# Zero-tile multiplies in TensorE's waits, and newly planned piece sequences, in a delta-rule and local-attention megakernel

## The chip, the cores and the metric

The kernel runs as one program on the 8 NeuronCores of one Trainium2 chip, which are two dies of four cores. No core sends data to another: each computes its own share of the output from its own inputs. The metric is the device time in microseconds (us) of the slowest core. Three runs of the kernel before took 537.13, 586.98 and 536.58 us, median 537.13 us.

## The reference

The input is x of shape (2, 2048, 256), all in 32-bit floats. Two sublayers follow each other, each with a residual and a layer norm. The first is a gated delta rule with 4 heads of 64, in chunks; the second is two layers of attention over windows of 128 tokens (the window itself and the one before it, 8 heads of 64) with a gated MLP. Cut to what matters:

```python
q, k, v = (silu(short_conv(x @ W, conv)) for W, conv in ...)        # q and k get a second silu
beta, gamma, mix = sigmoid(x @ Wb), sigmoid(x @ Wdec), sigmoid(silu(short_conv(x @ Wmix, conv_mix)) + mix_bias)
o_d = delta_rule_chunkwise(l2norm(q), l2norm(k), v * beta, beta)    # a triangular inverse per chunk, a state S carried on
o   = rms_norm((1 - mix) * o_d + mix * ema(v, gamma)) @ Wo
x   = layernorm(x + o)
for l in range(2):
    q, k, v = shift_token(x) @ wqkv[l]                              # q, k: l2 norm, scales, rotary
    x = x + softmax(local scores) @ v @ wo[l]
    h = layernorm(shift_token(x)) @ w1[l] + b1[l]
    x = x + (a * gelu(g)) @ w2[l] + b2[l]                           # a, g: the halves of h
x = layernorm(x_before_sublayer + x)
```

## The kernel before

Each core serves one of the 2 sequences and writes 4 of its 16 windows of 128 tokens (`OWN`). The delta rule carries a state through all windows, so each core runs it over the whole sequence, in 8 pairs of windows (`PAIRS`); the two attention layers run over the last 7 windows and fewer (`KEPT`).

The work is cut into stages, each a Python generator that emits one piece of instructions for one engine between two `yield`s. For the delta rule these are `projections` (letter P: `project`, L470 to 479, with the heads' products in L510 and L513), `averages` (A), `products` (M: the turns of `turn`, L525, and the key products, L562), `doublings` (D) and `end` (E). `doublings` inverts the triangular chunk matrices in 5 levels per pair; on TensorE each level has two halves, L581 with L585, and L593, and between the two ScalarE copies two banks (a_TG in L1045, a_G in L1047), after which VectorE subtracts (L851). `end` carries the state: a chain of products (L616, L626, L634, L654) with VectorE and ScalarE steps between each two. For the attention layers the stages are `front` (f: the projections L1530 and the turns L1515 and L1541), `attention` (a: scores L1564, turns of the probabilities L1576, values L1591 and L1603), `mlp` (m: output projection L1618, the turns L1626, L1634 and L1642 for the token shift and the norm, hidden products L1654 and L1657, down product L1666) and `closing` (o).

All engines run their pieces in an order that was worked out ahead of time and stands in the file as strings, one per engine (`ORDER_PE`, `ORDER_DVE`, `ORDER_ACT`, `ORDER_POOL`, from L339). `run` (L450) walks such a string and takes the next piece of the stage that each letter names. An engine's queue is in order, so a piece that waits holds up all behind it. What a piece needs is guarded by semaphores: a `Signal` counts an event, and a `Ring` (L74) hands out PSUM banks in turn and knows which reads of a bank's earlier use must be over (`last_read`). `prod` is the ring of the three banks a_turned for the delta rule's products; `f0` and `h1` are rings of one bank each in the attention layers. SyncE's loads and stores have an order of their own.

At the start TensorE multiplies a tile of zeros, `warm`, 8 times (`WARM`, L468), before the first weights have landed. Here are the ring's rule for a bank and the walk through a string:

```python
def last_read(self, *use):
    i = self.at[use] - len(self.banks)
    return [signal(*event) for signal, event in (self.readers(self.uses[i]) if i >= 0 else ()) if event in signal.value]
...
for letter in order:
    next(pieces[letter], None)
```

Of the kernel before, what the change touches and what calls it, by code (L numbers as in the profile page):

```python
# [101 lines left out]
def layers(nc, outer, t, a, out):  # L102
# [5 lines left out]
    with ExitStack() as ctx:  # L108
        ffn_weights(nc, outer, t)
        core = ExitStack()  # L110
        front = ExitStack()
# [236 lines left out]
        ORDER_DVE = (
            "AAAAMAAAAMAAAAAAAAAMMAPMAMAMAMMAAAAAAAAADDAMAAAMADMDMMDAMAMEDADAAMAAMAADADDADAAADAMEEMMADEMDAEMAMAAE"
            "AEAEEEDDEEAAEAEADAMAEEDADEAMADMAMEDMEEDMDAMMEADEEADAAAADEAAEEAAEDEEAEEEMEDAADMMADDEMEEMDAMADMDEEEMAE"  # L350
            "ADAAEEAAEDEEAEAADMMEEEDAAMAEDEMMEMAMDMAMADDAEMADAAAMAEAMEDEEMMEAEAEEEEEDDEDAAAEMEDEDAAAEDEMMDEAEMDEE"
            "EMMMEEDAMAEAAEADEAEAMAMMADMEDEAEMDAADAEEDEMMDMEEDMEEMMEDEMDEEEEMDMEMMEEDfDffDEDEDEEEDEEDEffffEffEDaa"
            "EEEaffffafafEaEEaaaaaEEEEaEEEfEffffEaaEfEaEaaamamamamamffafafmafmaafmmaamamaammaafafamfffamfaamaaaam"
            "aamamamafmffaffaafmaaamamaaaffmafmammamafaffamaafmfaafamaammammamafaafafmaffmafaamaammamamamafaaffmf"
            "afaamfamaaamaaammmaamafmfafaffaamfamamaaomammaamamafaaaafffmfamfmaomamamamamaaaaaamammommmmmmmmo"
        )
        ORDER_ACT = (
            "PPAPAPAAPAAPAAPPMAMPMPPAMAPAPAPMMAMMAMPMAPADDMPMDDMPAAADDAMPAMMDMDAMAMMPPDADPDAEDADMEPPMDDPMPEAEAMAD"
            "AMEDAMAMEDDPMDEDMAAMPEDDAMEDMPEMPMDEDAEMEADDAPAMEDDAPADMEDEAAMMMAPEDMDDMEDMPDEAEEDDPAADEDMAMPDDAMEMA"
            "EPMMAMPDAAEDDPEMPDMMDEAEAADDMMEAEMEMMDDEAPMMADDPAPDEPDEDAAEEDDEMDDEMDMEDAAEMADMDAMMAMAAEDMMEAADDEEDD"  # L360
            "MEDDEMDMDEMEDDMMMDMEMMEfDDfEEDDEfDDEffDDfEfDDEfffffafaEDfEafEfEafffEEfEfEaaaffafmffafmfmaaffafmffaaf"
            "fmamaffafffaamffaaamffmfffaaffmaffafamfmaaffmffaffaamfmaaffmfffafaamfmaaffffafmaamffaammffffaafmafaa"
            "fmmffafamfaaammammm"
        )
# [1826 lines left out]
```

## Time and profile before

| what | value |
|---|---|
| median of the runs | 537.13 us |
| the profiled execution's own time | 537.14 us |
| its span on the slowest core (core 1), first to last instruction | 535.2 us |
| spans of the 8 cores | 527.9 to 535.2 us |
| mean granted TensorE clock of the cores | 0.964 to 0.980 |
| busy on core 1: TensorE, its weight loads, VectorE, ScalarE, GpSimd | 474.4, 351.4, 370.3, 312.0, 245.4 us |

A busy share says how long an engine had an instruction in work; for TensorE that includes instructions that run at a lower clock. [...] In the rows a multiply of 32-bit floats appears as two records, so 8 multiplies of the program are a row of x16, while the order of the instructions counts 8. Time between the span and the execution's own time (1.9 us) lies outside the first and last instruction.

### The profile page before, as it was taken

The page shows a single profiled execution, that of the slowest core. Times are in us where ns is not written, and L with a number is a line of the kernel's source. Part 1 is how long each engine was busy: PE and PEld are TensorE (multiplying, and loading weights), DVE is VectorE, ACT ScalarE, POOL GpSimd, SP SyncE. Part 2 cuts the span into 40 slices and gives each one's busy share as a digit, 9 for nine tenths or more (in the row PEclk, how much of TensorE's full clock was granted, in tenths as well). Part 3 has the DMA queues.
Part 4 walks back from the last instruction along what each step waited for, and adds up shares of the span by engine and source line. Part 5 has one row for each costly group of instructions (what it writes and reads, how often), then busy time and mean ns, then how long its engine had stood idle before and what let it go on. Part 6 is the DMA issues. An engine that isn't in the chain of part 4 may idle for free.

```text
span 535.2 us, 14989 instructions; the slowest of 8 cores (527.9 to 535.2 us)
## 1 busy us (share of the span) xinstructions
PE 474.4 (89%) x5611; PEld 351.4 (66%) x5611; DVE 370.3 (69%) x1037; ACT 312.0 (58%) x810; POOL 245.4 (46%) x337
## 2 busy tenths in 40 slices
PE   7898999989988867888888898999999999999964
PEld 6776676766766655654565576776777766867853
DVE  2758668796897689655678657777678687594532
ACT  1776877869896394534553356656556555655401
POOL 1227444464553346657659342463455353454121
PEclk9889999999998599999999899999999999999888
DMA  7773000000000002100000800000000000000000
GB/s 154 165 191 114 29 2 2 2 2 2 2 3 1 4 1 67 41 9 2 2 2 1 322 2 1 2 1 1 3 2 0 4 1 2 1 10 4 11 10 10
DMA packets 18266, 15.87 MB, mean 30 GB/s; under 512 B 9150, under 2 KB 17044, under 8 KB 18196
## 3 DMA queue, kind: packets, MB, share of 16 engines
q1 hardware_dynamic: 17108, 14.65, 9.8%
q8 instruction: 45, 0.74, 0.6%
q10 hardware_dynamic: 1088, 0.27, 0.3%
q14 instruction: 25, 0.20, 0.1%
...
## 4 chain that ended last, share of the span: by engine, by line
PE 33%; issue 12%; POOL 8%; DVE 5%; ACT 2%; POOLq 0%; DVEq 0%; ACTq 0%
PE a_projected L1530 8%; PE a_Q L1654 4%; PE a_Q L1666 4%; PE a_Z L1654 3%; POOL f_rc L2029 2%; PE a_turned L1564 2%; PE a_Q L1618 2%; PE a_turned L1576 2%; PE a_Q L1591 2%; POOL f_qk L2035 1%; PE a_Q L1603 1%; PE a_projected L1541 1%; PE a_Z L1657 1%; POOL a_rn L1131 1%; POOL a_ro L1166 1%
## 5 line engine op out<-in xcount | busy, mean ns | idle before, releaser
L1940 ACT ACTIVATE f_E<-f_masked,f_nmax 128x192 f32<-128x192 f32 (+1 forms) x88 | 38.9, 444 | 15.8 <-DVE f_nmax L1751 15.6
L479 PE MATMUL a_projected<-a_xT,a_wA 128*128 128x256 f32 x160 | 44.4, 419 | 2.3 <-DMA a_wA<-in_Wk_dram 2.2
L1530 PE MATMUL a_projected<-r_wqkv,f_xT 128*128 128x512 f32 x80 | 40.4, 632 | 2.5 <-ACT f_xT L1896 2.5
L2024 POOL TENSOR_TENSOR f_rn<-f_rf,r_nhalf 128x8 f32<-128x8 f32 x24 | 40.2, 1673 | 2.0
L2029 POOL TENSOR_TENSOR f_rc<-f_rc,f_rs 128x512 f32<-128x512 f32 x24 | 30.4, 1268 | 14.2 <-DVE f_rs L1737 13.9
L479 PEld LDWEIGHTS a_projected<-a_xT,a_wA 128*128 128x128 f32 x160 | 30.9, 206 | 8.2 <-DMA a_xT<-in_xT_dram 2.4
L1751 DVE CUSTOM_DVE_ANT_0 f_masked<-r_mask,a_turned 128x192 f32<-128x192 f32 (+1 forms) x88 | 27.1, 349 | 13.0 <-PE a_turned L1564 12.8
L1045 ACT ACTIVATE a_TG<-a_Q 128x512 f32<-128x512 f32 x40 | 24.0, 600 | 18.0 <-PE a_Q L585 17.4
L1904 ACT ACTIVATE f_sq<-a_projected 128x512 f32<-128x512 f32 (+1 forms) x24 | 14.3, 597 | 32.8 <-PE a_projected L1530 27.0
L1530 PE MATMUL a_projected<-f_wqkv,f_xT 128*128 128x512 f32 (+1 forms) x68 | 32.3, 597 | 0.1
L593 PE MATMUL a_Q<-a_TG 128*64 128x128 f32 x160 | 26.7, 292 | 6.2 <-ACT a_G L1047 5.5
L1764 DVE TENSOR_SCALAR f_E<-f_E,f_rsum 128x192 f32<-128x192 f32 (+1 forms) x88 | 29.6, 378 | 1.6
L2022 POOL TENSOR_SCALAR f_rf<-f_ss 128x8 f32<-128x8 f32 x24 | 6.1, 256 | 51.5 <-DVE f_ss L1713 51.3
L593 PE MATMUL a_Q<-a_G,a_TG 128*64 128x128 f32 x160 | 27.2, 295 | 0.0
L1770 DVE COPY f_ET<-a_turned 128x384 f32<-128x384 f32 (+1 forms) x44 | 22.5, 511 | 6.5 <-PE a_turned L1576 6.2
L1823 DVE SCALAR_TENSOR_TENSOR f_uT<-a_Z,r_bias,f_gel 128x128 f32<-128x128 f32 (+1 forms) x50 | 14.4, 338 | 18.0 <-PE a_Z L1654 9.4
L593 PEld LDWEIGHTS a_Q<-a_TG 128*64 128x64 f32 x160 | 17.4, 142 | 13.9 <-ACT a_TG L1045 9.4
L2041 POOL TENSOR_SCALAR f_ve<-f_mv 128x1 f32<-128x1 f32 x10 | 2.3, 229 | 51.9 <-DVE f_mv L1797 51.8
L2035 POOL TENSOR_TENSOR f_qk<-f_rc,f_rn 128x512 f32<-128x512 f32 x24 | 25.6, 1066 | 0.9
L1960 ACT ACTIVATE f_gel<-a_Q,r_bias 128x128 f32<-128x128 f32 (+1 forms) x50 | 14.8, 363 | 16.8 <-PE a_Q L1654 16.7
L1530 PEld LDWEIGHTS a_projected<-r_wqkv,f_xT 128*128 128x128 f32 x80 | 14.2, 196 | 14.8 <-issue 10.9
L1576 PE MATMUL a_turned<-r_ident,f_E 128*128 128x128 f32 (+1 forms) x132 | 21.4, 270 | 1.6 <-DVE f_E L1764 1.4
...
## 6 DMA issues: line engine op xcount, KB each, us to landing
...
```

Of the source, the lines that this page charges most:

```text
L479: mm = pe.matmul(proj.bank(w, x)[:, f * T2:(f + 1) * T2], tile[:, k, :], xT[:, k, tokens], start=(k == 0), stop=(k == 1))
L593: mm = pe.matmul(second[half(e), of_pair(b)], TG[:, b * P + e * HP:b * P + (e + 1) * HP], G[:, of_pair(b)], start=True, stop=True)
L1045: act.activation(TG[:], Q[0][:], ACT.Copy).then_inc(*TG_ready.by(w, i))
L1530: mm = pe.matmul(bank[rows_in_front(l, w), :], xT[:, k, given_columns(l, w, w * W + 1 - k)], wqkv[l][:, k, part * INNER:(part + 1) * INNER ...
L1576: mm = pe.transpose(T[:, columns(l, w, i * W)], shares[own, i * W:(i + 1) * W], ident[own, own])
L1654: mm = pe.matmul(bank[:, columns(l, w, i * W)], w1[l][:, k, cols], zT[:, k, rows(l, w)], start=(k == 0), stop=(k == 1))
L1751: low = dve.tensor_tensor_reduce(masked[g % 2][own, j, :], mask[own, kind, j, :], S[j][own, (g % 2) * BAND:(g % 2 + 1) * BAND], 1.0, 3e38, ...
L1764: share = dve.tensor_scalar(E[g % 2][own, j, :], E[g % 2][own, j, :], rsum[own, h:h + 1], None, ALU.mult)
L1940: e = act.activation(E[g % 2][own, j, :], masked[g % 2][own, j, :], ACT.Exp, scale=-1.0, bias=nmax[own, h:h + 1], accum_out=psum_e[own, h: ...
L2024: pool.tensor_tensor(rn[:, part, :], rf[:, part, :], nhalf[:, 0:FH], ALU.pow).then_inc(*rn_ready.by(l, w, part))
L2029: pool.tensor_tensor(rc[:, part, :], rc[:, part, :], rs[:, part, :], ALU.add).then_inc(*rot_summed.by(l, w, part))
L2035: pool.tensor_tensor(qk[:, part, :].rearrange("p (h d) -> p h d", h=FH), rc[:, part, :].rearrange("p (h d) -> p h d", h=FH), along(rn[:, p ...
```

## The change

The strings of all four engines are replaced by others (the same letters for VectorE, ScalarE and GpSimd in another order; TensorE's keeps its 613 letters in another order and gets 33 times x and 50 times y in addition). The new letters name `idle_in`: a piece that looks up the ring's next use, waits until the reads of that bank's use before are over, and multiplies the zero tile by itself twice into that bank's first 128 columns; nothing reads the result, as the next use overwrites it. Letter x takes the bank from `prod` while that ring has uses left, then from `f0`; letter y takes it from `h1`. Where the ring has had no use yet, the piece is empty. The zero tile moves from the delta rule's storage to storage that lasts through the kernel (`r_zeros` in place of `a_warm`). Lines of the file move by 6 ahead of `idle_in` and by 20 behind it: L593 becomes L599, L1654 becomes L1674.

```diff
+    def free_for(self, i):
+        before = self.uses[i - len(self.banks):i - len(self.banks) + 1] if i < len(self.uses) else self.uses[-1:]
+        return [signal(*event) for use in before for signal, event in self.readers(use) if event in signal.value]
...
-        warm = sb("warm", [P, P])
+        warm = t["zeros"]
...
-            "ammmmmmmmmmmm"
...
+            "famfmmfmmfamafmaaaaafmmammafamfmamfammaaaafmfmammmaaxymamamaammaaammxmmmxyyxxmmmmxmmmyyyxxyyyxyxx"
...
-        def run(order, projections, averages, products, doublings, end, front, attention, mlp, closing):
+        def run(order, projections, averages, products, doublings, end, front, attention, mlp, closing, idle={}):
...
+            pieces.update(idle)
             for letter in order:
                 next(pieces[letter], None)
...
-            run(ORDER_PE, projections, averages, products, doublings, end, *ffn["tensor"](pe))
+            def idle_in(rings):
+                while True:
+                    ring = next((ring for ring in rings if ring.full.signalled < len(ring.uses)), rings[-1])
+                    i = ring.full.signalled
+                    if i > 0:
+                        for read in ring.free_for(i):
+                            pe.wait_ge(*read)
+                        for _ in range(2):
+                            pe.matmul(ring.banks[i % len(ring.banks)][:, 0:P], warm[:], warm[:], start=True, stop=True)
+                    yield
+
+            IDLE_RINGS = {"x": (prod, ffn["idle"][0]), "y": ffn["idle"][1:]}
+            run(ORDER_PE, projections, averages, products, doublings, end, *ffn["tensor"](pe),
+                {letter: idle_in(rings) for letter, rings in IDLE_RINGS.items()})
```

In the built program 31 of the 83 new letters emit their two multiplies (62 in all); the other 52 stand where their ring has had no use yet. Of the 31 places, 3 stand in the first 39 rows of TensorE's order, none in the stretch after that up to the last pairs of the delta rule, 6 in those pairs, 1 where the first MLP begins, 9 in the last two MLPs, and 12 (24 multiplies) behind the last down product of all.

Three places on TensorE follow, each as it stood before and as it stands now. First, in the last pairs of the delta rule, the turn of the gated output (a_o, L663 or L669), which VectorE and ScalarE deliver and read. Before:

```order
L525 MATMUL a_turned<-r_ident,a_qk 128x128 x4
L663 MATMUL a_Z<-r_ident,a_o 128x128 x2
L673 MATMUL a_Z<-a_woA,a_o3T 128x256 x2
L581 MATMUL a_Q<-r_ident,a_Sx 128x128 x2
L585 MATMUL a_Q<-a_Sx,a_KK 32x32 x16
L525 MATMUL a_turned<-r_ident,a_qk 128x128 x4
L562 MATMUL a_turned<-a_tT 64x64 x2
```

Now:

```order
L692 MATMUL a_turned<-r_zeros 128x128 x2
L587 MATMUL a_Q<-r_ident,a_Sx 128x128 x2
L591 MATMUL a_Q<-a_Sx,a_KK 32x32 x16
L669 MATMUL a_Z<-r_ident,a_o 128x128 x2
L692 MATMUL a_turned<-r_zeros 128x128 x2
L531 MATMUL a_turned<-r_ident,a_qk 128x128 x4
L679 MATMUL a_Z<-a_woA,a_o3T 128x256 x2
L622 MATMUL a_Z<-a_St,a_tT 128x128 x2
L531 MATMUL a_turned<-r_ident,a_qk 128x128 x4
L568 MATMUL a_turned<-a_tT 64x64 x2
```

The level's first half (L587, L591) moved ahead of the turn, and between the turn and the product that needs its copy (L679) there are now a zero-tile piece and the four turns of q and k.

Second, where the first MLP begins: f_yT and f_xT are copied by ScalarE, and L1530 (now L1550) is the next window's projection, which needs f_xT. Before:

```order
L1541 MATMUL a_projected<-r_ident,f_qk 128x128 x4
L1576 MATMUL a_turned<-r_ident,f_E 128x128 x3
L1626 MATMUL a_Z<-r_ident,f_x 128x64
L1634 MATMUL a_Q<-r_ident,f_yT 128x128
L1515 MATMUL a_projected<-r_ident,r_X 128x128 x2
L1530 MATMUL a_projected<-r_wqkv,f_xT 128x512 x2
L1576 MATMUL a_turned<-r_ident,f_E 128x128 x3
L1642 MATMUL a_Z<-r_ident,f_z 128x64 x2
```

Now:

```order
L1561 MATMUL a_projected<-r_ident,f_qk 128x128 x4
L1646 MATMUL a_Z<-r_ident,f_x 128x64
L1535 MATMUL a_projected<-r_ident,r_X 128x128 x2
L1654 MATMUL a_Q<-r_ident,f_yT 128x128
L1596 MATMUL a_turned<-r_ident,f_E 128x128 x3
L692 MATMUL a_Z<-r_zeros 128x128 x2
L1550 MATMUL a_projected<-r_wqkv,f_xT 128x512 x2
L1662 MATMUL a_Z<-r_ident,f_z 128x64 x2
```

The turn of X (now L1535) moved ahead of the turn back of f_yT, one turn of probabilities (now L1596) moved ahead of the projection, and a zero-tile piece stands right in front of the projection.

Third, the last MLP of all, where TensorE waits for VectorE's sums and norms (f_x, f_z, f_zT, f_uT). Before:

```order
L1666 MATMUL a_Q<-f_w_1,f_uT 128x256 x6
L1618 MATMUL a_Q<-f_wo,f_oT 128x256 x4
L1626 MATMUL a_Z<-r_ident,f_x 128x128
L1634 MATMUL a_Q<-r_ident,f_yT 128x128
L1642 MATMUL a_Z<-r_ident,f_z 128x128 x2
L1654 MATMUL a_Q<-f_zT,f_w_1 128x128 x8
L1654 MATMUL a_Z<-f_zT,f_w_1 128x128 x8
```

Now:

```order
L692 MATMUL a_projected<-r_zeros 128x128 x2
L1638 MATMUL a_Q<-f_wo,f_oT 128x256 x4
L1646 MATMUL a_Z<-r_ident,f_x 128x128
L1654 MATMUL a_Q<-r_ident,f_yT 128x128
L692 MATMUL a_projected<-r_zeros 128x128 x2
L692 MATMUL a_Z<-r_zeros 128x128 x4
L692 MATMUL a_projected<-r_zeros 128x128 x4
L1662 MATMUL a_Z<-r_ident,f_z 128x128 x2
L1674 MATMUL a_Q<-f_zT,f_w_1 128x128 x8
```

Nothing else moved here: a zero-tile piece stands in front of the output projection, and five of them (10 multiplies) between the turn back (L1634, now L1654) and the turn of the norm (L1642, now L1662).

## Rows read from the trace of the kernel before

**Rows 1.** Spans and mean granted clock of cores 1 and 3.

```profile
core 1: 535.2 us, clock 0.964
...
core 3: 532.9 us, clock 0.977
```

**Rows 2.** Core 1 by stretch: us, busy of PE, PEld, DVE, ACT, POOL (instructions), granted clock, DMA share, GB/s.

```profile
71.00:163.00 92.00, 84.09 (x1429) 62.42 (x1428) 75.75 (x161) 76.45 (x200) 43.76 (x66) 1.00 0.01 2
...
191.00:303.00 112.00, 91.54 (x1265) 61.20 (x1265) 80.61 (x222) 58.25 (x157) 67.31 (x93) 0.98 0.12 40
```

**Rows 3.** Core 1, the same columns, stretches with a lowered clock.

```profile
169.00:187.00 18.00, 16.04 (x232) 12.59 (x212) 11.54 (x32) 7.20 (x19) 6.14 (x10) 0.53 0.01 2
...
517.00:521.00 4.00, 3.27 (x15) 3.28 (x16) 0.67 (x2) 0.00 (x0) 0.00 (x0) 0.57 0.00 0
```

**Rows 4.** Core 2, start of TensorE's timeline: start, us, line, operation (records).

```profile
1.04 3.43 PE L468 MATMUL a_Z<-a_warm 128*128 128x128 f32 x16 [1.04 <-DVE a_warm L681]
5.62 3.69 PE L479 MATMUL a_projected<-a_xT,a_wA 128*128 128x256 f32 x16 [1.15 <-DMA a_wA<-in_Wk_dram]
```

**Rows 5.** Core 1, TensorE's timeline in the last MLP, with the wait before in brackets.

```profile
513.84 0.33 PE L1634 MATMUL a_Q<-r_ident,f_yT 128*128 128x128 f32 x1 [0.37 <-ACT f_yT L1952]
516.47 0.44 PE L1642 MATMUL a_Z<-r_ident,f_z 128*128 128x128 f32 x2 [2.30 <-DVE f_z L1805]
517.73 3.59 PE L1654 MATMUL a_Q<-f_zT,f_w 128*128 128x128 f32 x16 [0.82 <-DVE f_zT L1813]
521.15 1.95 PE L1654 MATMUL a_Z<-f_zT,f_w 128*128 128x128 f32 x16
522.94 0.61 PE L1654 MATMUL a_Q<-f_zT,f_w 128*128 128x128 f32 x4
...
526.09 3.02 PE L1666 MATMUL a_Q<-f_w,f_uT 128*128 128x256 f32 x12 [0.55 <-ACT f_gel L1964]
```

**Rows 6.** Core 0: four lines' instructions, ns min/median/max, first and last start.

```profile
L510 PE MATMUL a_projected<-a_xT,a_wmix x16: 379/379/379, 66.0 to 157.9; 128*4 128x256 f32 x16
...
L673 PE MATMUL a_Z<-a_woA,a_o3T x28: 379/379/483, 184.0 to 280.0; 128*128 128x256 f32 x28
...
L1642 PE MATMUL a_Z<-r_ident,f_z x20: 223/273/329, 295.8 to 509.4; 128*128 128x128 f32 x18, 64*128 64x64 f32 x2
...
L1634 PE MATMUL a_Q<-r_ident,f_yT x10: 272/328/328, 290.2 to 506.6; 128*128 128x128 f32 x10
```

**Rows 7.** Core 5: the same for three lines.

```profile
L673 PE MATMUL a_Z<-a_woA,a_o3T x28: 379/379/483, 186.4 to 282.4; 128*128 128x256 f32 x28
...
L1642 PE MATMUL a_Z<-r_ident,f_z x20: 221/273/475, 296.6 to 509.2; 128*128 128x128 f32 x18, 64*128 64x64 f32 x2
...
L1634 PE MATMUL a_Q<-r_ident,f_yT x10: 272/328/329, 292.6 to 506.3; 128*128 128x128 f32 x10
```

**Rows 8.** Core 5 by stretch, columns as in rows 2.

```profile
288.00:502.00 214.00, 204.72 (x1947) 153.08 (x1948) 150.42 (x522) 120.08 (x316) 91.10 (x105) 1.00 0.08 23
```

**Rows 9.** Core 1: the same as rows 6 for two lines.

```profile
L510 PE MATMUL a_projected<-a_xT,a_wmix x16: 379/379/380, 71.0 to 162.9; 128*4 128x256 f32 x16
...
L673 PE MATMUL a_Z<-a_woA,a_o3T x28: 379/379/483, 191.4 to 287.4; 128*128 128x256 f32 x28
```

**Rows 10.** Core 0 by stretch, columns as in rows 2.

```profile
158.00:184.00 26.00, 19.33 (x319) 14.61 (x317) 20.51 (x47) 15.28 (x41) 12.70 (x18) 0.87 0.01 3
292.00:298.00 6.00, 6.00 (x15) 2.66 (x16) 3.16 (x10) 1.27 (x5) 0.50 (x3) 0.72 1.05 392
488.00:496.00 8.00, 7.15 (x46) 6.51 (x48) 5.56 (x24) 4.29 (x13) 1.94 (x2) 0.79 0.05 16
```

**Rows 11.** Core 1, PE's waits: line, releaser, us in total, times, longest.

```profile
PE a_Q L593 <- ACT a_G L1047: 5.5, 9, 1.2
```

**Rows 12.** Core 3: the same as rows 6 for two lines.

```profile
L510 PE MATMUL a_projected<-a_xT,a_wmix x16: 379/379/380, 71.6 to 163.5; 128*4 128x256 f32 x16
...
L673 PE MATMUL a_Z<-a_woA,a_o3T x28: 379/379/483, 190.7 to 286.7; 128*128 128x256 f32 x28
```

More of the change, by code:

```diff
@@ L345, in layers @@
-            "maafmaaafmamamfammfmmfamaffaaaaammamamfamfmmfmamfamaafmaaafmammafamfmamafmmaaaafmfmammmaamamamaammaa"
-            "ammmmmmmmmmmm"
+            "xPxyyPyPyPPPMPyPxxyyPPPyyxxPxxxyyxyxPPyMMPMPPMxMyyPyPPPMyyMPPMyMEPyPPDMyyMxDxyMDPPDMMDPDPMDMDPDMPPDM"
+            "EDyMPDEPDEMDEMPPMMEDEDPEDPDPMPMDMEDEEPDMPEEDEMPDEPEDMEDEMMMDEDEPDPEDMPEDMDEPMDEEDPPMEDEMDEMPEDMEMDED"
+            "PEDEMPDEPEMDEEDMPDMPDEPEDEMMMDEPEDMEMPDDEPDEMPEMDMEDPDMEPDEDEDExEDMEDEEMEEDMDxDyMDMDExDyExMEEEMyMDDE"
+            "MExyEyEDEMEDEDEEDMMDxDMDMDEyMEEDyEDMEyMDEMEExxEfDEfEDEyyDEyyDEfDffDfEfEDEDfDfDEfyEyfaDffEaEaEEfEafEa"
@@ L351, in layers @@
[L351 to L355, printed above, removed]
+            "AAAAAAAAAAAMAMAAAAMMMAMAMAAMAMAAAMAAAAAAADADEMDDMAMDDMAMAAMDAMAAADAAAMAAAADADMDDEAAMAEEDMDMDAAMAMDEA"
@@ new lines, in layers @@
+            "EEAEAAEAEAEEEAEDAMMEEADDAEDAAPMEDEMMEDADAMEMAEEDMEEDAEAAAADAMAEEEEAADEADEDEAMAMEMDMEEADDMDAMAEDEEEAE"
+            "AMAAEEAEDAEEADAEEAMEADAMMAEMEMDMEDAMDAAMDADMAEMAEEDEAEAEEADEAMEMAEAAMAEEDEDDAAEDEEAMDMEEDMEMEDEMEDEM"
+            "AMDMAEEAMAAEAEAEADEAMAMADAAMEEDEADMMDAEDEMMEMDEEDMEEMEMDEMEDEEEMDMDMMEEEfDDffEEDEDEEEDEEffffEfDfDEaE"
+            "aEEaffffaffEEaaaEaaaaEEEEEEEfaEfffEaafEfaEEaaaamaammmfmfaafamfafamfmamaammamamfafaafaamfaaffmamaaama"
+            "maamaamamfffaafaffmmaaamaaaffafamammmamafafffmaaaaffamamaammammamffaamaaffamaafafmaammamamaamafffaam"
@@ L356, in layers @@
+            "fmafaafmaamaaamammaamafmfafafafmfamaamaamammaamamaafaaffafmfafommamamamamamaaaaaamamommmmmmommmo"
         )
         ORDER_ACT = (
[L358 to L361, printed above, removed]
@@ L369, in layers @@
+            "DMAEDEMDfffDfffDEEDffffffDfEEfffffffEEffffEEffmmfffffffmffffffffmffffffffffmfffffffmffffffffmffffffm"
+            "fffffffmfffffffmoomoo"
         )
@@ L1218, in sb @@
         return ctx.enter_context(nc.sbuf_tensor("r_" + name, shape, F32))
-    return {"X": sb("X", [P, KEPT * D]), "ident": sb("ident", [P, P]), "nhalf": sb("nhalf", [P, 8]),
+    return {"X": sb("X", [P, KEPT * D]), "ident": sb("ident", [P, P]), "nhalf": sb("nhalf", [P, 8]), "zeros": sb("zeros", [P, P]),
             "ln": sb("ln", [P, 2, DEPTH, 2]), "bias1": sb("bias1", [P, DEPTH, 2, NU])}
@@ L2099, in on_sync @@
             sp.wait_ge(y_stored[i], 16 * (OWN // 2))
-    return {"tensor": on_tensor, "vector": on_vector, "scalar": on_scalar, "gpsimd": on_gpsimd, "sync": on_sync}
+    return {"idle": (f0, h1), "tensor": on_tensor, "vector": on_vector, "scalar": on_scalar, "gpsimd": on_gpsimd, "sync": on_sync}
 def rope_tables(np):
```

22 lines of the change are left out of this document (10 added, 12 removed).

## The prediction

> **What bounds the kernel now.** I read the spans and clocks of the cores first: the metric is the slowest core, and the reader is to see that core 1 sets it at 535.2 us with a mean granted clock of 0.964, while core 3 at 532.9 us is close behind [rows 1]. The eight spans lie 7.3 us apart though all run the same program, so some of the time is not in the program. Next the busy time by stretch: on core 1 TensorE works 84.09 of the 92 us from 71 to 163, VectorE 75.75 and ScalarE 76.45, so there the engines feed each other in turn and TensorE is nearest to full. From 191 to 303 us, where the delta rule's last pairs run, TensorE works 91.54 of 112 us and so sits idle for 20.5 us [rows 2]. Between 303 and 514 us it is all but full, and no order of pieces gains much there. Then the granted clock in fine stretches: from 169 to 187 us it was 0.53 although TensorE was busy for 16.04 of the 18 us, and from 517 to 521 us 0.57 [rows 3]. [...] That is time which a change to TensorE's activity can reach.
>
> Do multiplies of zeros count as activity? The start tells. On core 2 sixteen records of the zero tile, 128 columns each, took 3.43 us, 0.21 us each; the next sixteen, 256 columns each, took 3.69 us, 0.23 us each. The rate per column doubled, and zeros were all that TensorE had done [rows 4]. So I take it that zero-tile pieces raise and hold the clock like others.
>
> **The change, term by term.** The price first. At the full clock 8 multiplies of 128 columns take 522.94 - 521.15 = 1.79 us, one 0.224, so a zero-tile piece (two) costs 0.45 us [rows 5]. Thirty-one pieces emit something: 19 ahead of the last down product and 12 behind it.
>
> The last MLP (e). The eight multiplies at 517.73 took 3.42 us to the next start, the eight after them 1.79. They stood at the lower level, behind a wait of 2.30 us for VectorE's norm and one of 0.82 us. Five pieces, 2.24 us, now fill the 2.30 us [rows 5]. With the clock kept: -1.6 us, all of it on the path, as TensorE, VectorE and GpSimd work strictly in turn here. Late next is the norm itself: the wait of 2.30 us stays, only filled.
>
> The last MLP but one (d). From the first norm turn to the last turn back core 0 needs 506.6 - 295.8 = 210.8 us [rows 6], core 5 506.3 - 296.6 = 209.7 us [rows 7]. Core 5 kept its clock at 1.00 through that stretch [rows 8], so a fall of the clock there costs 1.1 us. Two pieces stand in the wait now: -1.1 us.
>
> The first MLP (c). From the first output product of the delta rule (L673) to the first norm turn core 0 needs 295.8 - 184.0 = 111.8 us [rows 6], core 5 296.6 - 186.4 = 110.2 us [rows 7], and its clock held. So the fall costs 1.6 us. One turn and one zero-tile piece now stand in front of the projection that waited: -1.6 us.
>
> [...]
>
> The delta rule's last pairs (b). From the last L510 to the first L673 core 1 needs 191.4 - 162.9 = 28.5 us [rows 9], core 0 184.0 - 157.9 = 26.1 us [rows 6]. Core 0's clock of 0.87 over 26 us is 6.8 us at the lower level, against core 1's 16.9 us; its falls at (c) and (d) are in the next two rows, 3.4 us each [rows 10]. So 10.1 us of lower clock cost 2.4 us, 0.24 us each, since TensorE waits a good part of the time there anyway. Six pieces stand in this part now. All of it gone would be worth 2.4 + 6.8 x 0.24 = 4.0 us on core 1, none of it gone 0. I take the middle that a row shows, core 0's: -2.4 us.
>
> The pieces' own cost. The nine in the last two MLPs stand in waits such as the 2.30 us and 0.82 us [rows 5] and cost nothing there; without that cover 9 x 0.45 = 4.0 us. The ten ahead of them are 4.5 us if none falls into a wait, 0 if all do; I take two of ten, +0.9 us, as TensorE's idle share is high where seven of them stand. The bank that a piece waits for is the one that the ring's next use needs, and its readers are several pieces old, so I put that wait at 0; were it as long as the longest wait for a copied bank, 1.2 us [rows 11], ten would cost 12 us. The 12 behind the last down product take 24 x 0.224 = 5.4 us from 526.09 + 3.02 = 529.1, to 534.5 us, inside a span of 535.2 [rows 1, 5]: 0, or +4.2 us if they ran at the lower level.
>
> The new sequences. I counted, in TensorE's string, the pieces that stand in the 87 gaps between one piece of the inversion (letter D) and the next: 30 gaps hold more than before, 29 fewer, and two of 87 are empty before as after. A new order can at best close waits, 7.9 us from 71 to 163 and 20.5 us from 191 to 303 [rows 2], and can open as much. Nothing in the profile gives it a sign; I take 0, and keep a part of both ends for the range.
>
> Sum on core 1: -1.6 - 1.1 - 1.6 - 2.4 + 0.9 = -5.8, so 529.4 us. But the slowest core counts. Core 3 needs 190.7 - 163.5 = 27.2 us for (b) [rows 12], 1.1 us over core 0; with that, d and e, and nothing for c, it comes to 532.9 - 1.1 - 1.1 - 1.6 + 0.9 = 530.0 us. With the 1.94 us that the profiled execution has outside its span (537.14 against 535.2): 532.0 us. That execution stands at the median of the runs, 537.13.
>
> **The rivals.** First, the falls move: which core's clock falls differs (core 5 has no fall from 288 to 502 us, core 0 has two), so a short filling may shift them to other places. Only (e) is then sure: 537.1 - 1.6 = 535.5 us. For it: one place has only 0.45 us of filling. Against it: the waits of the last MLP are filled nearly whole. Chance 0.20.
>
> Second, all the lost clock comes back in full, half of the time at the lower level. Core 1's mean of 0.964 makes 535.2 x 0.036 / 0.5 = 38.5 us low [rows 1], half is 19.3, and 537.1 - 19.3 = 517.8 us. [...] Against it speak the 0.24 us per us of (b); (c) comes near it with 1.6 of 3.4. Chance 0.05.
>
> Third, the sequences close a third of the 20.5 us that TensorE sits idle from 191 to 303 us, on top of the forecast: 532.0 - 6.8 = 525.2 us. For it: turns now stand where the outputs' copies are waited for. Against it: that part is a chain through four engines, which an order can't shorten. Chance 0.11.
>
> Fourth, slower than before: the new order leaves the second half of a level (L593, now L599) uncovered between 71 and 163 us, where no zero-tile piece stands and VectorE and ScalarE are over four fifths busy. Each uncovered copy of a_G costs up to 1.2 us [rows 11]. From the fifth on (5.1 / 1.2) the forecast's gain is gone; ten give 532.0 + 12 = 544.0 us. For it: 71 of the 87 gaps hold other pieces now. Against it: as many gained a piece as lost one. Chance 0.13.
>
> **How the numbers follow.** The forecast, 532.0 us, has the remaining 0.51; its own range is 528 to 535.5. The range of 523.5 to 539 us takes in the first and third rival whole and the fourth up to six waits, and leaves the second and the fourth's far end out. About 2% is what a measurement of this kernel can tell from no change: 526.4 and 547.9 us. Faster by over 2%: the second rival, most of the third and a little of the forecast, 0.15. Slower by over 2% needs 13 such waits: 0.03. Within: 0.82.
>
> **What would show it.** Right: the granted clock is 1.00 from 490 us to the last down product on all cores; the eight first hidden products of the last MLP take 1.8 us on every core; L510 to L673 takes 26 us or less; (c) is 110 us on most cores; the stretch up to L510 is as long as before. Wrong: hidden products of the last MLP still at 3.4 us would fell the reading that zeros count; a stretch from 71 to 163 us that is longer or shorter by 3 us or more would say that the sequences, not the clock, decide; and TensorE idle in front of zero-tile pieces would say that their banks' readers are late.

## The result, and the profile after

The kernel after takes 530.15 us in the median of 4 runs (528.82 to 537.11), beside 537.84 us (4 runs, 536.58 to 586.98) for the kernel before: a ratio of 0.986 with a 95% interval of 0.981 to 0.990. That is a gain of 1.0 to 1.9%, inside the 2% that the prediction took for the edge. The profiled execution of the kernel after was the slowest of the four, 537.11 us, as its cores 0, 4 and 6 lost time in the first 60 us; the other five end between 523.0 and 524.0 us, and the rows below are of core 1, one of these.

The spans and mean granted clocks, as in [rows 1]:

```profile
core 1: 524.0 us, clock 0.984
...
core 4: 535.2 us, clock 0.962
```

Core 1 by stretch (us; busy of PE, PEld, DVE, ACT, POOL with instructions; granted clock; DMA share; GB/s). The first and third answer to [rows 2], the second to the first of [rows 3], the last to the second of [rows 3]; the three between show where the clock is lowered now:

```profile
73.00:165.00 92.00, 84.58 (x1432) 62.58 (x1408) 78.92 (x167) 77.24 (x202) 45.87 (x68) 0.98 0.01 3
165.00:190.00 25.00, 20.22 (x395) 15.51 (x395) 20.76 (x51) 18.24 (x50) 11.94 (x18) 1.00 0.01 3
188.00:300.00 112.00, 96.83 (x1225) 67.26 (x1225) 81.17 (x221) 53.72 (x141) 67.08 (x92) 0.94 0.15 53
137.00:145.00 8.00, 6.51 (x85) 4.97 (x83) 6.22 (x19) 4.29 (x12) 5.45 (x7) 0.79 0.01 2
196.00:206.00 10.00, 8.80 (x115) 7.23 (x116) 6.16 (x16) 2.37 (x7) 2.94 (x4) 0.66 0.21 62
265.00:274.00 9.00, 8.10 (x75) 6.72 (x76) 4.29 (x14) 5.34 (x14) 1.15 (x2) 0.62 0.00 0
490.00:522.00 32.00, 28.99 (x248) 24.91 (x247) 12.27 (x40) 6.86 (x20) 6.90 (x11) 1.00 0.03 10
```

The reader is to see where the clock is 1.00 and where not. From 165 to 190 us, where it had been 0.53 for 18 us, it is now 1.00, and from 490 us to the end as well. But from 188 to 300 us it is 0.94, where it was 0.98 before, and two stretches make that: around 198 to 205 and 266 to 273 us TensorE runs at 0.50 (the whole of the stretch from 267 to 272 us, say), and it is busy for 8.80 of the 10 and 8.10 of the 9 us of the stretches around them. A third, 3.4 us long, lies around 140 us. None of the eight cores had those falls before.

The lower level that the prediction reckons with is 0.50 of the clock that the rows give as 1.00. Core 1 before, columns as above:

```profile
170.00:186.00 16.00, 14.22 (x168) 11.13 (x169) 9.90 (x29) 6.10 (x17) 5.22 (x8) 0.50 0.01 2
...
187.00:190.00 3.00, 1.97 (x49) 1.48 (x25) 2.02 (x5) 2.67 (x7) 1.98 (x5) 1.00 0.03 5
```

With these two, the 18 us at 0.53 [rows 3] hold 18 x 0.47 / 0.5 = 16.9 us at 0.50.

The last MLP on core 1, TensorE's timeline with the wait before in brackets, as in [rows 5]:

```profile
504.85 1.06 PE L692 MATMUL a_Z<-r_zeros 128*128 128x128 f32 x8
505.75 1.06 PE L692 MATMUL a_projected<-r_zeros 128*128 128x128 f32 x8
506.86 0.44 PE L1662 MATMUL a_Z<-r_ident,f_z 128*128 128x128 f32 x2
508.12 2.05 PE L1674 MATMUL a_Q<-f_zT,f_w 128*128 128x128 f32 x16 [0.82 <-DVE f_zT L1833]
510.01 1.95 PE L1674 MATMUL a_Z<-f_zT,f_w 128*128 128x128 f32 x16
...
514.95 3.02 PE L1686 MATMUL a_Q<-f_w,f_uT 128*128 128x256 f32 x12 [0.55 <-ACT f_gel L1984]
...
522.47 1.06 PE L692 MATMUL a_projected<-r_zeros 128*128 128x128 f32 x8
```

The wait of 2.30 us for VectorE's norm has become zero-tile multiplies, and the first eight hidden products take 510.01 - 508.12 = 1.89 us in place of 3.42. The trailing multiplies end at 523.5 us, before the span does (524.0).

Three lines on core 1 with their first and last starts, as in [rows 6], [rows 7] and [rows 9]:

```profile
L516 PE MATMUL a_projected<-a_xT,a_wmix x16: 379/379/379, 68.1 to 160.3; 128*4 128x256 f32 x16
...
L679 PE MATMUL a_Z<-a_woA,a_o3T x28: 379/379/483, 183.3 to 281.6; 128*128 128x256 f32 x28
...
L1662 PE MATMUL a_Z<-r_ident,f_z x20: 222/273/328, 295.0 to 507.0; 128*128 128x128 f32 x18, 64*128 64x64 f32 x2
```

From the last mixing product (L516, before L510) to the first output product (L679, before L673) it is 183.3 - 160.3 = 23.0 us, against 28.5 on the same core before [rows 9]. From there to the first norm turn (L1662, before L1642) it is 295.0 - 183.3 = 111.7 us.

The same four cuts, taken on every core, make a table for all kernels of this study. (a) runs to the last mixing product, (b) to the first output product, (c) to the first norm turn, (d) to the last turn back, (e) to the end of the span; each is the median of 8 cores of one profiled execution, with the lowest and highest where they differ by over 0.5 us. The ratio is to the kernel before on the same chip.

| kernel | us, median of the runs | ratio, 95% interval | (a) | (b) | (c) | (d) | (e) |
|---|---|---|---|---|---|---|---|
| before | 537.84 | | 160.5 (157.2-163.5) | 27.2 (26.0-29.1) | 111.8 (110.1-111.8) | 210.7 (209.7-210.8) | 21.4 |
| after | 530.15 | 0.986 [0.981, 0.990] | 160.2 (158.5-167.9) | 22.9 | 112.4 (111.7-115.3) | 209.2 | 19.8 |
| e1 | 536.39 | 1.000 [0.998, 1.002] | 161.4 (157.6-162.9) | 24.3 (22.9-24.8) | 112.9 (112.2-117.1) | 209.4 (209.2-211.4) | 22.1 (21.7-23.2) |
| e2 | 533.54 | 0.995 [0.993, 0.997] | 160.6 (157.1-163.3) | 28.4 (26.0-29.3) | 111.7 (110.1-111.9) | 209.7 | 19.8 |
| e3 | 530.29 | 0.989 [0.987, 0.992] | 158.5 (157.0-166.7) | 22.9 | 112.3 (108.3-115.3) | 209.2 | 19.8 |
| e4 | 529.21 | 0.986 [0.985, 0.988] | 159.8 (158.0-162.4) | 23.0 (22.9-24.4) | 112.3 (111.7-113.6) | 209.2 | 19.8 |
| e5 | 526.71 | 0.983 [0.978, 0.987] | 159.1 (156.0-163.6) | 22.9 | 108.0 (107.9-111.0) | 209.2 | 19.8 |
| e6 | 526.26 | 0.982 [0.978, 0.985] | 158.0 (156.0-164.4) | 23.0 | 108.0 (107.9-111.1) | 209.2 | 19.8 |
| e7 | 534.55 | 0.997 [0.994, 1.000] | 159.8 (157.5-165.1) | 23.6 (22.9-24.4) | 112.3 (110.7-115.4) | 209.2 | 19.8 (19.7-21.4) |
| e8 | 530.46 | 0.990 [0.987, 0.992] | 159.3 (156.5-163.5) | 22.9 | 112.2 (111.8-112.5) | 209.2 | 19.8 |
| e9 | 532.25 | 0.988 [0.982, 0.994] | 159.6 (157.6-164.4) | 24.7 (24.6-25.2) | 112.1 (111.3-113.0) | 209.7 | 19.7 |
| e10 | 523.39 | 0.972 [0.967, 0.977] | 159.0 (156.7-163.6) | 23.0 | 107.1 | 209.2 | 19.8 |
| e11 | 531.41 | 0.987 [0.982, 0.992] | 160.8 (158.6-163.8) | 23.0 | 112.5 (110.9-115.4) | 209.2 | 19.8 |

So, between these profiled executions, the change won 4.3 us in (b), 1.5 in (d) and 1.6 in (e), and lost 0.6 in (c).

### The profile page after: what moved, and what is told of

The parts are those of the page before. It is cut to its first block, busy times and chain, and to the rows that moved or that the text cites. A ratio compares the mean times of both kernels' runs of the same rounds, so it can differ in the third digit from the quotient of the medians.

```text
span 535.2 us, 15244 instructions; the slowest of 8 cores (523.0 to 535.2 us)
## 1 busy us (share of the span) xinstructions
PE 487.4 (91%) x5735; PEld 364.5 (68%) x5735; DVE 370.1 (69%) x1037; ACT 318.0 (59%) x814; POOL 244.2 (46%) x337
## 4 chain that ended last, share of the span: by engine, by line
PE 31%; issue 15%; POOL 12%; DVE 10%; ACT 5%; POOLq 0%; DVEq 0%; ACTq 0%
PE a_projected L1550 6%; PE a_Z L1674 3%; PE a_Q L1674 3%; POOL f_rc L2049 2%; PE a_Q L1686 2%; POOL f_qk L2055 2%; POOL f_rn L2044 2%; PE a_turned L1584 2%; PE a_projected L1561 1%; PE a_Q L1611 1%; PE a_turned L1596 1%; POOL a_rn L1151 1%; PE a_Q L1638 1%; DVE f_E L1784 1%; PE a_Q L1623 1%
## 5 line engine op out<-in xcount | busy, mean ns | idle before, releaser
L1550 PE MATMUL a_projected<-r_wqkv,f_xT 128*128 128x512 f32 x80 | 40.4, 633 | 1.5 <-ACT f_xT L1916 1.5
L1065 ACT ACTIVATE a_TG<-a_Q 128x512 f32<-128x512 f32 x40 | 23.9, 597 | 29.3 <-PE a_Q L591 29.1
L485 PEld LDWEIGHTS a_projected<-a_xT,a_wA 128*128 128x128 f32 x160 | 29.8, 203 | 8.5 <-DMA a_xT<-in_xT_dram 2.4
L599 PE MATMUL a_Q<-a_TG 128*64 128x128 f32 x160 | 27.7, 300 | 7.7 <-issue 3.7
L1550 PE MATMUL a_projected<-f_wqkv,f_xT 128*128 128x512 f32 (+1 forms) x68 | 32.2, 598 | 0.0
L1784 DVE TENSOR_SCALAR f_E<-f_E,f_rsum 128x192 f32<-128x192 f32 (+1 forms) x88 | 29.1, 372 | 1.6
L599 PE MATMUL a_Q<-a_G,a_TG 128*64 128x128 f32 x160 | 28.5, 305 | 0.0
L599 PEld LDWEIGHTS a_Q<-a_TG 128*64 128x64 f32 x160 | 18.2, 147 | 14.9 <-issue 7.4
L1596 PE MATMUL a_turned<-r_ident,f_E 128*128 128x128 f32 (+1 forms) x132 | 22.3, 279 | 3.7 <-DVE f_E L1784 2.8
L1550 PEld LDWEIGHTS a_projected<-r_wqkv,f_xT 128*128 128x128 f32 x80 | 14.4, 199 | 14.6 <-issue 11.8
```

The costliest lines, as they stand in the source:

```text
L485: mm = pe.matmul(proj.bank(w, x)[:, f * T2:(f + 1) * T2], tile[:, k, :], xT[:, k, tokens], start=(k == 0), stop=(k == 1))
L599: mm = pe.matmul(second[half(e), of_pair(b)], TG[:, b * P + e * HP:b * P + (e + 1) * HP], G[:, of_pair(b)], start=True, stop=True)
L1065: act.activation(TG[:], Q[0][:], ACT.Copy).then_inc(*TG_ready.by(w, i))
L1550: mm = pe.matmul(bank[rows_in_front(l, w), :], xT[:, k, given_columns(l, w, w * W + 1 - k)], wqkv[l][:, k, part * INNER:(part + 1) * INNER ...
L1596: mm = pe.transpose(T[:, columns(l, w, i * W)], shares[own, i * W:(i + 1) * W], ident[own, own])
L1784: share = dve.tensor_scalar(E[g % 2][own, j, :], E[g % 2][own, j, :], rsum[own, h:h + 1], None, ALU.mult)
```

## The experiments

The first question is how much belongs to the zero-tile pieces and how much to the new sequences. The first experiment keeps the sequences and takes the pieces out; the second keeps the old sequences and puts in the pieces of the last two MLPs and the trailing ones.

**e1: the new sequences alone.** All letters x and y removed, as here at the end of TensorE's order:

```diff
-            "famfmmfmmfamafmaaaaafmammafamfmamfammaaaafmfmammmaaxymamamaammaaammxmmmxyyxxmmmmxmmmyyyxxyyyxyxx"
+            "mamaaaaafmaammfammfmmfamafaaaaammamfmafamfmmfmmfamafmaaaaafmammafamfmamfammaaaafmfmammmaamamamaammaa"
+            "ammmmmmmmmmmm"
```

> The new kernel with all 83 letters x and y taken out: the new sequences of all engines alone. Theory A (the clock gives the gain): the stretch from the last mixing product to the first output product of the delta rule goes from the new kernel's 23.0 us back to 26 us or more with a lowered clock there, the last stretch (last turn back to the end) from 19.8 to 21.3 us, and the whole time to about 535 us against 530.2 with the zero tiles. Theory B (the new sequences give it): the first of these stays at 23 us with the clock at 1.00, only the last stretch goes to 21.3 us, and the whole comes to about 532 us.

It took 536.39 us, ratio 1.000: the sequences alone are worth nothing in the sum, 1.4 us worse than theory A's 535. Neither theory has (b) right. The stretches say that this nothing is made of parts: (b) falls from 27.2 to 24.3 us, on one core to 22.9, while (c) grows to as much as 117.1 and (e) to 22.1. Of (e), 23.1 and 23.2 us on cores 0 and 1 are not the sequences' alone, as these two show a granted clock of 0.81 there as well (core 0 from 503 to 507 us), a third level beside 1.00 and 0.50; on the other six it is 21.8 to 22.5. Core 3, the one with 22.9:

```profile
L516 PE MATMUL a_projected<-a_xT,a_wmix x16: 379/379/379, 68.1 to 158.7; 128*4 128x256 f32 x16
...
L679 PE MATMUL a_Z<-a_woA,a_o3T x28: 379/379/483, 181.6 to 283.4; 128*128 128x256 f32 x28
```

By stretch (columns as above), its clock is 1.00 in (b) and low in (c) and at the end:

```profile
158.00:184.00 26.00, 19.66 (x370) 14.41 (x362) 22.22 (x53) 18.98 (x52) 13.35 (x19) 1.00 0.01 3
184.00:303.00 119.00, 101.46 (x1252) 69.36 (x1251) 83.03 (x223) 55.31 (x147) 68.29 (x93) 0.90 0.14 46
495.00:530.00 35.00, 22.82 (x178) 18.80 (x176) 11.30 (x35) 5.67 (x15) 6.90 (x11) 0.85 0.03 12
```

The other seven cores have a fall in (b). So the new order shortens (b) by 3 us in the median without any zero tile, and has lower clocks behind.

**e2: the old sequences with the pieces of the last two MLPs.** All four strings as before, and TensorE's end with the letters; its last line, which breaks elsewhere:

```diff
-            "ammmmmmmmmmmm"
+            "aaammxmmmxyyxxmmmmxmmmyyyxxyyyxyxx"
```

> The sequences of the kernel before on all engines, with the zero-tile pieces of the last two MLPs and those behind the last product alone, at the new kernel's places. Theory A (zero tiles hold the clock): the last stretch is 19.8 us on every core instead of 21.3, the stretch before it 209.2 to 209.7 us instead of 210.8, the rest as in the kernel before; the whole about 535 us, 2.7 us under the kernel before. Rival (the new order ahead of the tail shifts the phase in which the tail starts and that keeps the clock): 21.3 us, and no gain.

533.54 us, 2.8 less than before on that chip (536.33). On all 8 cores (d) is 209.7 to 209.8 and (e) 19.7 to 19.8 us; (b) and (c) are as before. Core 3 shows all four cuts at once, 189.7 - 160.4 = 29.3 us for (b) and 511.1 - 301.4 = 209.7 for (d):

```profile
L516 PE MATMUL a_projected<-a_xT,a_wmix x16: 379/379/380, 68.5 to 160.4; 128*4 128x256 f32 x16
...
L679 PE MATMUL a_Z<-a_woA,a_o3T x28: 379/379/483, 189.7 to 285.8; 128*128 128x256 f32 x28
...
L1662 PE MATMUL a_Z<-r_ident,f_z x20: 222/273/330, 301.4 to 513.9; 128*128 128x128 f32 x18, 64*128 64x64 f32 x2
...
L1654 PE MATMUL a_Q<-r_ident,f_yT x10: 273/328/329, 296.0 to 511.1; 128*128 128x128 f32 x10
```

So terms (d) and (e) of the prediction hold with the old order too: they are the zero tiles' own. For (d) the new order without pieces does as well (209.2 to 209.6 us on six cores of e1); there the pieces were one of two ways.

**e3: no trailing pieces.** The order ends with the last down product:

```diff
-            "famfmmfmmfamafmaaaaafmammafamfmamfammaaaafmfmammmaaxymamamaammaaammxmmmxyyxxmmmmxmmmyyyxxyyyxyxx"
+            "famfmmfmmfamafmaaaaafmammafamfmamfammaaaafmfmammmaaxymamamaammaaammxmmmxyyxxmmmmxmmm"
```

> The new kernel without the 12 pieces (24 multiplies) behind the last down product. Theory: they end 1.6 us ahead of the last store, so the time is the new kernel's within 0.5 us and the last stretch stays at 19.8 us. Rival: TensorE's end is waited for or its multiplies slow the last norm, then the last stretch is shorter by 1 us or more.

530.29 us with (e) at 19.8: the 12 trailing pieces do nothing, neither good nor bad.

**e4 and e11: turns in place of products.** The pieces turn the zero tile three times (e4) or four times (e11) in place of two products:

```diff
-                        for _ in range(2):
-                            pe.matmul(ring.banks[i % len(ring.banks)][:, 0:P], warm[:], warm[:], start=True, stop=True)
+                        for _ in range(3):
+                            pe.transpose(ring.banks[i % len(ring.banks)][:, 0:P], warm[:], ident[:])
```

> The new kernel with three turns (transposes of the zero tile against the identity, about 0.16 us each) in every zero-tile piece in place of two products (0.22 us each): the same time of TensorE, another kind of work. [...]

> Each zero piece is four turns of the zero tile in place of two products (three turns gave 529.2 us, with a fall at 166 to 172 on 3 of 8 cores; two products 530.2 us, with no such fall on any of 24 cores). Theory D (turns count by their time, and three were merely shorter than two products): no fall at 166 to 172 on any core, 22.9 to 23.1 us there, 529 to 530 us. Rival E (turns hold the clock less than products whatever their number): falls there on 2 to 4 cores again, 24.3 us on these, 529 to 531 us.

e4 took 529.21 us, e11 531.41 (ratios 0.986 and 0.987). In the last MLP turns hold the clock on 8 of 8 cores (19.7 to 19.8 us); core 1 of e4, timeline:

```profile
504.44 0.82 PE L692 MATMUL a_Z<-r_ident,r_zeros 128*128 128x128 f32 x6
505.10 0.82 PE L692 MATMUL a_projected<-r_ident,r_zeros 128*128 128x128 f32 x6
506.58 0.44 PE L1662 MATMUL a_Z<-r_ident,f_z 128*128 128x128 f32 x2 [0.66 <-DVE f_z L1825]
507.83 2.05 PE L1674 MATMUL a_Q<-f_zT,f_w 128*128 128x128 f32 x16 [0.82 <-DVE f_zT L1833]
509.72 1.95 PE L1674 MATMUL a_Z<-f_zT,f_w 128*128 128x128 f32 x16
```

Four turns in a group took 0.65 us on core 1 before (L525 at 119.10 us), 0.16 each, but from start to start a row of six here has 0.11 each. Three turns take about 0.33 us (505.10 - 504.44 = 0.66 for six), less than the expected three times 0.16, two products 0.45, and a wait of 0.66 us is left before the norm turn. In (b) three turns let the clock fall on three cores (24.3 to 24.4 us there), while with products it never fell in the profiled executions of after, e3 and e8 (24 cores). With four turns, 0.44 us, (b) is 22.9 to 23.0 us on all 8 cores. So (b) agrees with theory D, that turns which take as long as two products hold the clock where these do; the time, 531.41, is above the 529 to 530 of that theory, and one execution of eight cores can't rule out that turns count for a little less.

**e7: one multiply per piece.** `range(2)` becomes `range(1)`:

> The new kernel with one multiply in each zero-tile piece in place of two. If the pieces hold the clock by how long TensorE works in the wait, the last MLP's wait of 2.3 us is filled with 1.1 us and some cores should fall there (last stretch 21.3 us on these), and the stretch after the last mixing product goes from 23.0 to 24.3 us on some; the whole 531 to 533 us. If a touch is enough: 19.8 and 23.0 us on all cores, the whole 530 us.

534.55 us, most of the gain gone. Cores 4, 5 and 6 lose the clock in the last MLP (21.3 to 21.4 us for (e)), four cores in (b). On core 4 a wait of 1.19 us for f_z stays open behind the pieces, and the first eight hidden products take 514.26 - 511.25 = 3.01 us:

```profile
509.99 0.44 PE L1662 MATMUL a_Z<-r_ident,f_z 128*128 128x128 f32 x2 [1.19 <-DVE f_z L1825]
511.25 3.22 PE L1674 MATMUL a_Q<-f_zT,f_w 128*128 128x128 f32 x16 [0.82 <-DVE f_zT L1833]
514.26 2.45 PE L1674 MATMUL a_Z<-f_zT,f_w 128*128 128x128 f32 x16
```

So on these three cores it was not enough that something stood in the wait; with two multiplies per piece no core lost the clock there (19.8 us for (e) in the kernel after). How full the wait is was not all that counted, as the same wait of 1.18 us stays open on the other five cores and their clock held.

**e5, e6 and e10: pieces where the clock fell anew.** The rows of core 1 of the kernel after show what stands ahead of the fall at 197 us (timeline): two waits of 0.93 and 1.30 us within 2.9 us, and then product groups at the lower clock (L640 takes 1.11 us at 200.20 and took 0.68 at 191.15).

```profile
191.15 0.68 PE L640 MATMUL a_Z<-a_u,a_X 64*64 64x64 f32 x8
...
194.91 0.41 PE L587 MATMUL a_Q<-r_ident,a_S 128*128 128x128 f32 x2 [0.93 <-issue]
195.25 0.36 PE L591 MATMUL a_Q<-a_S,a_L 64*32 64x32 f32 x32
196.91 0.68 PE L622 MATMUL a_Z<-a_St,a_tT 128*128 128x128 f32 x4 [1.30 <-DVE a_om L894]
...
198.10 1.12 PE L632 MATMUL a_Z<-a_r,a_R 64*64 64x64 f32 x16 [0.29 <-DVE a_r L880]
...
200.20 1.11 PE L640 MATMUL a_Z<-a_u,a_X 64*64 64x64 f32 x8
```

e5 puts 14 more pieces x in front of such waits, at about 140, 195 and 262 us; e6 adds four multiplies at the start; e10 moves two of the 14, one of them to the other side of the turns of q and k whose copy it waited for, and puts two more at 111 us. The lines taken out and put in first are those of e5, the last is that of e10:

```diff
-            "MExyEyEDEMEDEDEEDMMDxDMDMDEyMEEDyEDMEyMDEMEExxEfDEfEDEyyDEyyDEfDffDfEfEDEDfDfDEfyEyfaDffEaEaEEfEafEa"
+            "DxxxDEMExyEyExxDxxEMEDEDEEDMMDxDMDMDEyMEEDyEDMEyMDEMEExxEfDEfEDEyyDEyyDEfDffDfEfEDEDfDfDEfyEyfaDffEa"
+            "EaEEfExxxafxEaEyffEEaaffEaEaEaaEaffamafmfmayfmfmamaaaaammfmmafmfammfafmfmamaaaaaafmmafmmafmfamfmafam"
...
+            "EaEaEEfExxaxxfEaEyffEEaaffEaEaEaaEaffamafmfmayfmfmamaaaaammfmmafmfammfafmfmamaaaaaafmmafmmafmfamfmaf"
```

> The new kernel with 14 zero-tile pieces more (28 multiplies) in front of the waits at which the new kernel's clock falls: three ahead of the fourth full-size raw turn (about 136.5 us, a wait of 1.5 us), three, two and two around 186, 193 and 194 us (waits of 1.4, 0.95 and 1.3 us), three and one around 261 and 264 us (waits of 1.5 and 0.7 us). Theory (the falls at 138, 197 and 265 us, which the new kernel has on its cores, are from those waits): no fall there, the stretch from the first output product to the first norm turn 108 to 109 us instead of 111.7 to 112.5, the stretch ahead of the last mixing product 1 us shorter; the whole about 526 us. Rival (a piece only moves the fall to the next weak place, or its 0.45 us delays the chain): the stretch stays at 111 us or more and the whole at 529 to 531 us.

> The same with 12 instead of 8 multiplies of the zero tile at the start, which fill TensorE up to the first weights' landing (about 6 us). Theory: the first projections run at the full clock on all cores (16 records in 3.7 us, none with 5.4 or 6.4), cores start the recursion within 157 to 161 us, and the slowest core gains up to 2.7 us over the run without; the whole about 524 to 525 us. Rival (the late cores are late by their loads and by stalls of instruction issue): no change within 0.5 us.

> The version with 14 more zero pieces (526.7 us) with two changes: two pieces more before the product with a_r that waited 1.14 us at 111 us, and the piece that waited 1.33 us for f_qT at 264 us put ahead of that projection instead, four pieces in all around the next projection. Theory: the falls that were left in that version on some cores (111 to 117 and 264 to 273) go, the stretch behind the first output product is 107.9 to 108.0 us on all 8 cores (110.6 and 111.0 on two of them before), and the time is 524 to 526 us. Rival (the rest is set by the loads at the start, where cores 4, 5 and 7 lost 4 to 7 us): within 0.8 us of 526.7, and the slowest core is one with falls ahead of 60 us.

e5 took 526.71 us and e6 526.26, no clear difference between them, so the longer start gains nothing; (c) falls from 112.4 to 108.0, as e5's theory had it, but two cores of each kept a fall around 264 to 276 us, (c) 110.6 to 111.1. e10 took 523.39 us, faster than the kernel before by 2.3 to 3.3% and faster than the kernel after. (c) is 107.0 to 107.1 us on all 8 cores, and six cores have a mean clock of 1.000. Core 6 in the place shown above:

```profile
190.38 1.16 PE L693 MATMUL a_turned<-r_zeros 128*128 128x128 f32 x8
...
192.01 1.16 PE L693 MATMUL a_turned<-r_zeros 128*128 128x128 f32 x8
193.37 0.68 PE L623 MATMUL a_Z<-a_St,a_tT 128*128 128x128 f32 x4 [0.20 <-DVE a_om L895]
```

(c) of the same core by stretch, and three lines; (b) is 179.7 - 156.7 = 23.0, (c) 286.8 - 179.7 = 107.1 us:

```profile
180.00:287.00 107.00, 95.22 (x1289) 66.61 (x1288) 80.93 (x218) 56.76 (x151) 66.70 (x91) 1.00 0.12 39
```

```profile
L517 PE MATMUL a_projected<-a_xT,a_wmix x16: 379/379/379, 66.2 to 156.7; 128*4 128x256 f32 x16
...
L680 PE MATMUL a_Z<-a_woA,a_o3T x28: 379/379/483, 179.7 to 273.4; 128*128 128x256 f32 x28
...
L1663 PE MATMUL a_Z<-r_ident,f_z x20: 223/273/328, 286.8 to 498.9; 128*128 128x128 f32 x18, 64*128 64x64 f32 x2
```

This is direct: pieces at the new falls, and nothing else, take (c) from 112.4 to 107.1 us. They also take the stretch from the first to the last mixing product to 156.7 - 66.2 = 90.5 us, against 92.2 on core 1 of the kernel after with its fall around 140 us. The rival of e10 is half right: the slowest cores, 3 and 4, are those with falls ahead of 60 us (both (a) 163.6), but the time is 3.3 us below 526.7, where it allowed 0.8.

**e8: a longer start.** `WARM` 12 in place of 8.

> The new kernel with 12 instead of 8 multiplies of the zero tile at the start and nothing else. Theory: first projections at the full clock on all cores, the slowest core up to 2.7 us earlier, the whole 528 to 530 us. Rival (loads and issue stalls decide who is late): the whole 530 us as in the new kernel.

530.46 us, as the kernel after: nothing gained, as the rival had it.

**e9: the old sequences with pieces at their own falls.** e2 with nine pieces more, seven and two (the expectation says ten), such as these:

```diff
-            "EPDMDEPDEMMEDEDMDPEDEDEDEEDEDMEEMEEDDEMDMDMDMEEEDMMDEDEMEEEDEDEEDMEEDMDMDDMMEDEDEDEMMEDMEMEEEDfEfEDE"
+            "EPDMDEPDEMMEDEDMDPEDExxDExDExEDEDMExxEMEEDDEMDMDMDMEEEDMMxDEDEMEEEDEDEEDMEEDMDMDDMMEDEDEDEMMEDMEMEEE"
```

> Old sequences on all four engines, with the zero pieces of the last two MLPs and behind them as in the change, and ten more pieces at the old order's own falls: seven in front of the last inverse of the last pairs and the chain behind it (two before the product that waited 1.10 us for a_R, one and one before waits of 0.41 and 0.49, two before the wait of 0.84, one before a later wait for a_G) and two in front of the first MLP's projection that waited 1.16 us for f_xT. Theory A (the sequences are needed: the new order alone took 24.3 us for the stretch from the last mixing product to the first output product with a fall in it, 22.9 without): the old order with its clock held needs 24.4 us or more there (26.1 - 6.8 x 0.24), the first MLP's stretch 110.2, and the time is 530 to 532 us, at or above the change. Rival B (only the clock counts): 23 us there, 110 or less behind it, 527 to 529 us, below the change's 530.2. Rival C (the falls only move to the next wait): 533 to 534 us, as with the last two MLPs filled alone (533.5).

532.25 us, nearest to theory A, though (c) is longer than it said: with the old order there is no gain beyond the change, even at a mean clock of 0.987 to 0.997. (b) is 24.6 to 24.7 where no fall is left, (c) 111.3 and more, of which about 1.1 us is the pieces' own (110.2 without them [rows 7]). Most of it is one piece of the three in (c), which first waited 0.56 us for a reader of its bank, as on core 0:

```profile
189.58 0.71 PE L692 MATMUL a_turned<-r_zeros 128*128 128x128 f32 x4 [0.56 <-ACT a_tT L1049]
```

The same core by stretch, clock 1.00 throughout, and three lines:

```profile
160.00:185.00 25.00, 20.49 (x344) 15.87 (x343) 20.84 (x48) 15.70 (x43) 13.28 (x18) 1.00 0.01 3
185.00:297.00 112.00, 92.26 (x1281) 62.44 (x1280) 80.66 (x224) 58.17 (x154) 66.82 (x91) 1.00 0.11 32
```

```profile
L516 PE MATMUL a_projected<-a_xT,a_wmix x16: 379/379/379, 68.1 to 160.0; 128*4 128x256 f32 x16
...
L679 PE MATMUL a_Z<-a_woA,a_o3T x28: 379/379/483, 184.7 to 281.9; 128*128 128x256 f32 x28
...
L1662 PE MATMUL a_Z<-r_ident,f_z x20: 222/273/332, 296.0 to 508.6; 128*128 128x128 f32 x18, 64*128 64x64 f32 x2
```

Beside core 6 of e10, also at 1.00 in these stretches, the old order needs (160.0 - 68.1) - 90.5 = 1.4 us more from the first to the last mixing product, 24.7 - 23.0 = 1.7 in (b), 111.3 - 107.1 = 4.2 in (c), of which 1.1 is the pieces', and 0.5 in (d). So the new sequences are worth 6.7 us once the clock is held, and without pieces (e1) nothing is left of it.

## Why the prediction was right, and where its steps were not

The forecast of 532.0 us lies 1.9 us above the measured 530.15, and inside 2% of before as it said. Part of that closeness is luck. The forecast was added up on core 3: -1.1 in (b), nothing in (c), -1.1 in (d), -1.6 in (e) and +0.9 for the pieces, together -2.9. On core 3 the profiled executions have (b) from 27.2 to 23.0 us, (c) from 110.1 to 112.5, (d) from 210.7 to 209.2 and (e) from 21.3 to 19.8, together -4.8: a gain in (b) that is 3.1 us larger than forecast, and a loss of 2.4 us in (c) that was not forecast, cover each other in part. Its steps:

- **(e) and (d) held.** 1.6 us predicted and, in the median, measured in the last MLP; 1.1 predicted and 1.5 measured in the last but one, of which 0.5 is the new order's (209.2 against 209.7 in e2).
- **Zeros count as activity.** Held: e2 has nothing but zero tiles added and wins 2.8 us.
- **(b) was too small: -2.4 us by the step, -5.5 on core 1.** Its slope held. It gave 28.5 - 4.0 = 24.5 us for the old order with no fall at all, and e9 measured 24.6 to 24.7 on cores that have none. What failed was the choice: it took the middle, with 6.8 us of low clock left, where no fall is left on any core; and 1.6 us more came from the new order, which the step on the sequences had at 0. It also counted six pieces into this part; four stand there (core 1, from 166 to 182 us), and two behind the first output product, in (c).
- **(c) failed: -1.6 us on core 1, measured 0, and +0.6 in the median.** The fall at the first MLP's projection did go, as the step said: its four records take 1.98 or 1.99 us on all eight cores of the kernel after, where core 0 needed 3.54 before. But the same stretch got two new falls, 6.8 us each, in front of it. e5 and e10 show that these cost 4 to 5 us. Two cores, 4 and 6, got one more 8 us ahead of the norm turn, behind a wait of 1.12 to 1.13 us for r_X, and have 115.3 us; in e3 it is cores 0 and 2, with 113.7 and 115.2. This is the first rival, right in one stretch of four: the step asked only whether the old fall is filled, not which waits the new order opens.
- **"The sequences: 0" was right as a sum (ratio 1.000 in e1) and wrong as a reason.** They save 6.7 us and give it back in lower clocks. That holds even up to the last mixing product, where nothing seems to change: core 1 needs 160.3 - 68.1 = 92.2 us from the first one on, 91.9 before [rows 9], but with a fall of 3.4 us in it, and 90.5 without (e10). The third rival's mechanism, sequences that save time between 191 and 303 us, is real, at less than half of its 6.8 us: 110.2 - 107.1 = 3.1 us in (c), clock held on both sides ([rows 7], e10). It needed a held clock there, which the change doesn't have.
- **The pieces' cost, +0.9.** Not measured alone. That trailing pieces cost nothing held (e3). So did the wait for a bank at 0 in the kernel after, as core 1 shows none in front of its pieces; it is no rule, as e9's piece with 0.56 us shows. Where pieces fill waits the cost is small: core 6 of e3, which has only one fall of 3.4 us in (c), needs 108.2 us there, and by the 0.34 us per us below it would need 107.0 with none, an estimate, against 107.1 in e10 with 11 pieces more in (c).
- **The second rival's half.** From the first to the last mixing product, where TensorE is busy for 84 of 92 us, a fall of 3.4 us costs 92.1 - 90.5 = 1.6 us (e3, cores 4 and 0), 0.47 us per us. One fall of 3.4 us made (b) 24.3 in place of 22.9 us (e1), 0.41; the two falls of (c) cost 111.7 - 107.1 = 4.6 us for 13.6, 0.34. The half was the author's estimate; these rows come near it in the place where TensorE is nearly full and stay below it where it waits, 0.24 in the old (b).
- **The fourth rival fell.** The second half of a level now waits for a_G for 4.0 us in all, no longer than 0.6 at once, against 5.5 and 1.2 before [rows 11]:

```profile
PE a_Q L599 <- ACT a_G L1067: 4.0, 11, 0.6
```

Left open is why the longer fall of (b) cost only 0.24 us per us in the old order, and what starts the early falls of single cores.
